# Graph network layers: edge list ahead of x, statistics by four tiles, compares shared, landings counted twelve back, rows weighted in pairs

### What does this kernel compute?

```python
h = relu(layernorm(x))
# two attention layers: 4 heads of 64 columns, then 1 head of 256; self loops added to the edges
h = h @ W;  e = leaky_relu(al_s[src] + al_d[dst], 0.2)
alpha = exp(e - segment_max(e, dst)[dst]);  alpha /= segment_sum(alpha, dst)[dst]
h = segment_sum(alpha * h[src], dst) + b        # relu between the layers
x = x + h
# edge network
h = relu(layernorm(x))
m1 = (h @ W_node + b_node)[src] * (dist @ W_dist + b_dist)
m2 = edge_h @ W_edge + b_edge
h = segment_sum(tanh(concat(m1, m2) @ W_comb), dst)
return x + h / norm(h)
```

### What does the change do?

The edge list's loads start after fewer presets, and ScalarE's queue loads the first weights, then waits for the last and source columns of the edge list, and only then loads x; the other weights are loaded behind the compares. Layer-norm statistics are computed in groups of four tiles, interleaved with the projection, in the first projection and in the last. VectorE makes six shares during the projection, and ScalarE the other ten after it, each in two passes: absolute difference from the key, then relu(1 - difference). The first fourteen operations of the tables that VectorE makes are moved, unchanged, into early_tables, with one that makes the negated key. find_starts runs as one piece ahead of the picks. The attention columns are stored on ScalarE's queue with a semaphore of their own. Landings are counted twelve gathers back (16 semaphores in place of 8). In the first layer one-hot and weighting take two steps at once, in eight buffers. Before find_starts four gathers are issued, not eight, and 36, not 32, before the node maxima.

```diff
 RING = BATCHES * TURN
-LANDING = 8
-BEHIND = 4
+LANDING = 16
+BEHIND = 12
 
 SPARE = 10
...
 
-FIRST_GATHERS = 8
-NOW_A, NOW_B = 32, 24
+FIRST_GATHERS = 4
+NOW_A, NOW_B = 36, 24
 
...
-EARLY_SHARES = 4
+
+EARLY_SHARES = 6
...
-        sp.wait_ge(rows_preset, 5)
+        sp.wait_ge(rows_preset, 1)
...
         for c in range(KEYS):
             last = dve.tensor_scalar(below[:, c, :], iota_f[0:KEY_ROWS, :], last_f[:, c:c + 1], None, ALU.is_gt)
+            if c < 2:
+                dve.wait_ge(ab_turned, c + 1)
+                dve.tensor_copy(ab_t[:, c, 0:2, :], ps_ab[c][:, 0:2, :]).then_inc(ab_kept, 1)
+                dve.tensor_copy(ab_t[0:EC - 2 * P, c, 2, :], ps_ab[c][0:EC - 2 * P, 2, :]).then_inc(ab_kept, 1)
+            elif c == 2:
+                dve.wait_ge(steps_ready, 1)
+                dve.tensor_copy(k.step_tile_p[:, :], ps_steps[0:VP, :]).then_inc(step_idx, 1)
         last.then_inc(below_ready, 1)
-        for n in range(2):
-            dve.wait_ge(ab_turned, n + 1)
-            dve.tensor_copy(ab_t[:, n, 0:2, :], ps_ab[n][:, 0:2, :]).then_inc(ab_kept, 1)
-            dve.tensor_copy(ab_t[0:EC - 2 * P, n, 2, :], ps_ab[n][0:EC - 2 * P, 2, :]).then_inc(ab_kept, 1)
-
-        dve.wait_ge(steps_ready, 1)
-        dve.tensor_copy(k.step_tile_p[:, :], ps_steps[0:VP, :]).then_inc(step_idx, 1)
+
+        early_tables(dve)
...
+    def compare_scalar(act, i):
+
+
+        if i == EARLY_SHARES or i % (SHARES // 4) == 0:
+            act.wait_ge(hot_in[i * 4 // SHARES], 32)
+        part = k.hot[0:HOT, i * SHARE * P:(i + 1) * SHARE * P]
+        away = k.step_ex[0:HOT, 0:SHARE * P // 2].bitcast(BF16)
+        act.wait_ge(k.key_ready, 1)
+        at_least(act, k.hot_rest, i - EARLY_SHARES)
+        act.activation(away, part, ACT.Abs, bias=k.minus_key[0:HOT, :]).then_inc(k.away_ready, 1)
+        act.wait_ge(k.away_ready, i - EARLY_SHARES + 1)
+        act.activation(part.bitcast(FP8), away, ACT.Relu, bias=1.0, scale=-1.0, saturate=False).then_inc(k.hot_rest, 1)
+
+    def find_starts(dve):
 
         link = links[0]
         node_b = bcast(node_f, [[1, NT], [0, TE]])
-        if part == 0:
-            dve.wait_ge(rows_in, 16 * NT)
-            link(dve.tensor_tensor(cmp, rows, node_b, ALU.is_lt))
-        elif part == 1:
-            link(dve.tensor_reduce(count, cmp, AX_X, ALU.add))
-        elif part == 2:
-            link(dve.tensor_tensor(cmp, rows, node_b, ALU.is_equal))
-        elif part == 3:
-            link(dve.tensor_reduce(has, cmp, AX_X, ALU.max))
-        else:
-            link(dve.scalar_tensor_tensor(start, node_tile_f, float(TE), count, ALU.mult, ALU.add))
-            link(dve.tensor_scalar(has, has, -float(SKIP), float(SKIP), ALU.mult, ALU.add))
-            dve.tensor_tensor(k.start_at[:, :], start, has, ALU.add).then_inc(k.start_ready, 1)
-
-    return tables_vector, rest_tensor, rest_vector, compare, find_starts
+        dve.wait_ge(rows_in, 16 * NT)
...
         act.wait_ge(preset, 1)
+        for c in range(2):
+            act.dma_start(k.w1[:, c, 0:H * (C + 1)].rearrange("p (h n) -> p h n", h=H)[:, :, 0:C],
+                          w1[c * P:(c + 1) * P, :].rearrange("p (h n) -> p h n", h=H)).then_inc(w1_in, 16)
+        for n, a in enumerate((att_s1, att_d1)):
+            act.dma_start(att[:, n, :], everywhere(a, D)).then_inc(w1_in, 16)
+        act.wait_ge(k.last_in, 16)
+        act.wait_ge(k.src_in, 16)
         for n in range(NT // GROUP):
             first, whole = GROUP * n, min(GROUP, NT - 1 - GROUP * n)
             act.dma_start(k.x[:, first:first + whole, :],
                           x[first * P:(first + whole) * P, :].rearrange("(i p) c -> p i c", p=P)
                           ).then_inc(k.x_in[n], 16)
         act.dma_start(k.x[0:NLAST, NT - 1, :], x[(NT - 1) * P:N, :]).then_inc(k.x_in[NT // GROUP - 1], 16)
-        for c in range(2):
-            act.dma_start(k.w1[:, c, 0:H * (C + 1)].rearrange("p (h n) -> p h n", h=H)[:, :, 0:C],
-                          w1[c * P:(c + 1) * P, :].rearrange("p (h n) -> p h n", h=H)).then_inc(w1_in, 16)
-        for n, a in enumerate((att_s1, att_d1)):
-            act.dma_start(att[:, n, :], everywhere(a, D)).then_inc(w1_in, 16)
+
+    def other_weights(act):
...
+    def prepare(dve, g):
+
+        for v in range(AT_ONCE * g, AT_ONCE * (g + 1)):
+            if x_ready and v % AT_ONCE == 0:
+                dve.wait_ge(x_ready[g], 32 if g == groups - 1 else 16)
+            if sums_in:
+                dve.wait_ge(scaled, v + 1)
+            dve.bn_stats(stats[:, v, :], x_in[:, v, :]).then_inc(stat_chain, 1)
+            if sums_in and v + 2 < NT:
+                add_sums(dve, v + 2)
+        dve.wait_ge(stat_chain, AT_ONCE * (g + 1))
+        for v in range(AT_ONCE * g, AT_ONCE * (g + 1)):
+            dve.bn_aggr(mv[:, v, :], stats[:, v, :]).then_inc(aggr, 1)
+
+    def add_sums(dve, v):
+        dve.scalar_tensor_tensor(x_in[:, v, :], k.nodes[:, v, 0:D], inv[:, v, :], x_in[:, v, :], ALU.mult,
+                                 ALU.add).then_inc(scaled, 1)
+
+    def finish(dve, g):
+        few = slice(AT_ONCE * g, AT_ONCE * (g + 1))
+        dve.wait_ge(root, g + 1)
+        links[0](dve.reciprocal(rstd[:, few], rstd[:, few]))
+        dve.scalar_tensor_tensor(shift[:, few], mv[:, few, 0], -1.0, rstd[:, few], ALU.mult, ALU.mult
+                                 ).then_inc(normed, 1)
...
+        if norm:
+            prepare(dve, 0)
+            prepare(dve, 1)
+            finish(dve, 0)
+            for g in range(groups):
+                if g + 2 < groups:
+                    prepare(dve, g + 2)
+                if g + 1 < groups:
+                    finish(dve, g + 1)
+                body(g)
+                if beside:
+                    beside(dve, g)
+        else:
+            rolled(dve, groups, body)
...
-        sp.wait_ge(stored, all_stored)
+        sp.wait_ge(alpha_out, 16)
...
-        if compare:
-            for i in range(EARLY_SHARES):
-                compare(dve, i)
+        if find_starts:
+            find_starts(dve)
...
-            share = EARLY_SHARES + g * G // SHARE
-            if compare and g * G % SHARE == 0 and share < SHARES:
-                compare(dve, share)
             dve.wait_ge(rows_read, g + 1)
             dve.tensor_reduce(as_t[:, :, g * G:(g + 1) * G].rearrange("p h g -> p g h"), pick[g % PICKS], AX_X,
                               ALU.max).then_inc(summed, 1)
-            if find_starts and g % PICKS == 1 and g < 5 * PICKS:
-                find_starts(dve, g // PICKS)
...
+    MSGS = 8 if H > 1 else SUMS
+    onehot = room.take(TE, [MSGS, P])
+    msg = (k.x[0:TE, 0:NT - 1, :].rearrange("p i c -> p (i c)")[:, 0:MSGS * cols].rearrange("p (s c) -> p s c", c=cols)
+           if H > 1 else None)
...
+                if H > 1:
+                    pool.wait_ge(msg_ready, (v - RING) // 2 + 1)
+                else:
+                    pool.wait_ge(summed, v + 1 - RING)
...
+                if H > 1 and s % 2 == 0:
+
+                    m = s % MSGS
+                    at_least(dve, summed, v + 2 - MSGS)
+                    dve.tensor_tensor(onehot[:, m:m + 2, :], bcast(k.iota_n[0:TE, :], [[0, 2], [1, P]]),
+                                      bcast(k.step_dst[:, bass.ds(v, 2)], [[1, 2], [0, P]]), ALU.is_equal)
+                    dve.wait_ge(rows.landed, v + 2)
+                    dve.tensor_tensor(msg[:, m:m + 2, :].rearrange("p s (h c) -> p (s h) c", h=H),
+                                      rows.pair(TURN * batch + s).rearrange("p (h c) -> p h c", c=D // H + 1),
+                                      bcast(step_ex[:, bass.ds(v, 2), :], [[1, 2 * H], [0, D // H + 1]]),
                                       ALU.mult).then_inc(msg_ready, 1)
...
+            def beside(dve, g):
+                if g == 2:
+                    tables(dve)
+                elif g < 4:
+                    for i in range(EARLY_SHARES // 3):
+                        compare(dve, EARLY_SHARES // 3 * (g - g // 3) + i)
+                if g == 3:
+                    rest_vector(dve)
+
+            def behind(act):
+                for i in range(EARLY_SHARES, SHARES):
+                    compare_scalar(act, i)
+                other_weights(act)
```

More of the change, by code:

```diff
@@ L240, in of, with pair @@
         return self.ring[:, bass.ds(slot, 1), :].rearrange("p a c -> p (a c)")
+    def pair(self, slot):
+        return self.ring[:, bass.ds(slot, 2), :].rearrange("p a c -> p (a c)")
 def prepare_edges(k, block, room, src, dst):
@@ L328, in prepare_edges @@
     k.hot_ready = k.sem("hot_ready")
+    k.hot_rest = k.sem("hot_rest")
+    k.key_ready = k.sem("key_ready")
+    k.away_ready = k.sem("away_ready")
     links = []
@@ L441, in rest_tensor, with early_tables @@
         pe.matmul(ps_flags[:, 1, :], rowflag4[:, 1, :], k.mirror[:, :], start=True, stop=True).then_inc(flag_turned, 1)
+    def early_tables(dve):
+        link = links[0]
+        dve.wait_ge(consts, 5)
+        link(dve.tensor_copy(part_f, part_i))
```

(127 more changed lines are left out.)

42 lines of the change are left out of this document (17 added, 25 removed).

### What did one profiled run look like?

How to read it: one execution, slowest core, us unless ns; L and a number is a source line. 1 busy time by engine, 2 the same in 40 slices (tenths; PEclk the granted TensorE clock), 3 DMA queues, 4 the chain that set the end, 5 groups by cost and what they waited for, 6 DMA issues and landing times. The chain is left out here.

```text
span 1713.1 us, 36071 instructions
## 1 busy us (share of the span) xinstructions
PE 1256.9 (73%) x7647; PEld 964.9 (56%) x7647; DVE 1147.7 (67%) x3224; ACT 497.3 (29%) x1434; POOL 1127.7 (66%) x1142
## 2 busy tenths in 40 slices
PE   2664079998887875619988887874497888888894
PEld 2464067775555544618766665652365666666673
DVE  7598588886666663426655554456586777777797
ACT  1300023332222212003332222220353444444454
POOL 4347777777777764576777776674177777777771
PEclk9788579999999977659998999896699999999997
DMA  7602358887777752329877777762276666666673
GB/s 201 189 18 73 85 168 243 237 238 205 201 201 203 210 142 63 89 73 269 236 211 207 211 212 204 208 186 65 91 232 186 193 192 187 191 190 190 187 224 97
DMA packets 252033, 300.13 MB, mean 175 GB/s; under 512 B 81796, under 2 KB 223476, under 8 KB 251263
## 3 DMA queue, kind: packets, MB, share of 16 engines
q1 hardware_dynamic: 197369, 180.58, 34.2%
q0 software_dynamic: 46800, 113.69, 25.4%
q10 hardware_dynamic: 7754, 4.71, 1.1%
HBM read 224.60 MB, written 74.59 MB: 175 GB/s over the span
## 5 line engine op out<-in xcount | busy, mean ns | idle before, releaser
L234 POOL DMA_INDIRECT ring<-atable_dram,step_src x336 | 342.9, 1021 | 146.7 <-DMA ring<-atable_dram,step_src 52.0
L234 POOL DMA_INDIRECT ring<-btable_dram,step_src x336 | 318.3, 947 | 130.2 <-DMA ring<-btable_dram,step_src 78.7
L1556 POOL DMA_INDIRECT ring<-node_dram,step_src x320 | 315.3, 985 | 112.6 <-issue 81.1
L1381 DVE TENSOR_TENSOR nodes<-bank,nodes 128x260 f32 (+1 forms) x672 | 285.2, 424 | 146.2 <-PE bank L1357 143.2
L1299 ACT ACTIVATE work<-bank 128x384 f32<-128x384 f32 x313 | 153.4, 490 | 533.0 <-PE bank L1341 530.3
L1357 PE MATMUL bank<-ring,work 128*128 (+1 forms) x672 | 212.7, 428 | 63.0 <-issue 44.6
L1357 PE MATMUL bank<-work 128*128 128x260 f32 x672 | 211.5, 422 | 56.7 <-DVE work L1393 55.8
L1606 PE MATMUL bank<-w_comb,ring 128*128 128x256 f32 x672 | 223.8, 417 | 0.2 <-ACT ring L1566 0.2
L1614 PE MATMUL bank<-ring 128*128 128x256 f32 x672 | 209.0, 394 | 0.4 <-ACT ring L1571 0.4
L1340 PE MATMUL bank<-w_edge_comb,work 128*128 128x256 f32 x626 | 195.9, 395 | 0.0
L1393 DVE TENSOR_TENSOR work<-ring,step_ex 128x260 f32 (+1 forms) x336 | 143.1, 426 | 66.2 <-POOLq L228 65.8
(11 more groups left out here) (229 smaller groups left out, 1770.7 us busy)
## 6 DMA issues: line engine op xcount, KB each, us to landing
ring<-parts_dram SPq DMA_DIRECT2D x336, 192.0 KB
parts_dram<-work SPq DMA_DIRECT2D x156, 384.0 KB
x_nodes<-in_edge_attr_dram SPq DMA_DIRECT2D x40, 256.0 KB
hot<-in_edge_attr_dram SPq DMA_DIRECT2D x38, 256.0 KB
ring<-atable_dram,step_src POOLq DMA_INDIRECT x336
ring<-btable_dram,step_src POOLq DMA_INDIRECT x336
ring<-node_dram,step_src POOLq DMA_INDIRECT x336
x_nodes<-in_edge_attr_dram SPq DMA_DIRECT2D x40, 128.0 KB
```

Source lines behind the costliest of these rows:

```text
L234: pool.indirect_dma_start(self.ring[:, v % RING, :], None, table_dram, bass.IndirectOffsetOnAxis(ap=k.step_src[:, v:v + 1], axis=0)).then_ ...
L1381: dve.tensor_tensor(to, ps[b], to, ALU.add).then_inc(added, 1)
L1556: pool.indirect_dma_start(node[:, v % RING, :], None, table_dram, bass.IndirectOffsetOnAxis(ap=k.step_src[:, v:v + 1], axis=0)).then_inc(n ...
```

### What were the times without the change?

| | |
|---|---|
| median of 3 runs | 1714.33 us |
| profiled execution, its time / its span | 1714.86 / 1713.1 us |
| PE, DVE, ACT, POOL busy | 73%, 67%, 29%, 66% |
| mean granted TensorE clock | 0.878 of full speed |
| DMA moved | 300.13 MB, mean 175 GB/s |
| first / second layer's gathers busy | 342.9 / 318.3 us, 336 each |
| edge network's gathers busy | 315.3 us, 320 |

### Did it help?

Change in run time: -5.0%.

The changed kernel takes 1629.23 us (median of 4 runs, 1627.74 to 1632.10), the kernel before 1713.88 us (4 runs, 1711.89 to 1719.13). The ratio is 0.9504, with a 95% interval of 0.9478 to 0.9529: 85 us saved. The profiled execution has a span of 1626.0 us.

A forecast was written before the change was run, and what follows sets the result against it. GpSimd's row transfers were taken to set the pace where the change acts. Gains of 15 + 11 + 5 + 25 + 10 + 5 + 3 = 74 us gave 1640 us, expected between 1608 and 1675.

The forecast's parts named there:

- GpSimd sets the pace of the message stages, and about 0.08 us a gather is real waiting: Both message stages: of 0.38 us idle a gather, 0.30 is issue; counting twelve back saves about 21 us in each layer.
- the weighting in pairs: First layer's messages: paired weighting saves VectorE time, which was not taken as the limit, so it gains nothing.
- the four rows fetched earlier: First layer's messages: four rows fetched before the stage were to add 5 us of gain.
- Twelve steps left over at the end cost 6 and 10 us: End of each message stage: twelve steps instead of four remain after the last gather, leaving net gains of 15 and 11 us.
- The search for starts ahead of the picks lets the scatters begin 30 us earlier, 25 us net: Before the first messages: scatters start about 30 us earlier relative to the projection's end, less 5 us for extra gathers.
- ScalarE needs 4.8 us for each of its ten shares of the compares and stays just ahead of the picks: Before the first messages: ScalarE's two passes take about 4.8 us a share, 48 us for ten, just ahead of the picks.
- The first projection ends 10 us earlier: First projection: the earlier edge list and statistics in groups were to end it some 10 us sooner.
- The last projection gains 5 us, the earlier attention columns 3: Last projection about 5 us shorter; attention columns coming earlier save 3 us.
- The edge network stays as it is: Edge network: the prediction gave it no term, so no gain or loss.

### Why was the prediction right, and where it was wrong?

The main cause of the 85 us: landings counted twelve gathers back instead of four, worth about 50 us (with that alone undone the kernel took 1681.66 us instead of 1629.23, a ratio to the kernel before of 0.9798 instead of 0.9504). 40 us of it lie in the two message stages, 28 in the second layer's and 12 in the first's. Beside it, the stretch from the first projection's end to the first message became 31 us shorter, 5 of them by the landings too, and eight stalls in the edge network went away, worth 23 to 25 us. The grouped statistics took 16 to 19 us back (1613.34 us without them). So the forecast of 1640 us was right on what limits the kernel, but that it came so near was luck: 25 us that nobody forecast stood in for 10 us forecast in the first projection, which became a loss of 16.

**GpSimd sets the pace of the message stages, and about 0.08 us a gather is real waiting.** Right for the second layer: 1.33 us a gather became 1.24, with the 0.30 us of issue alone left idle, and the count by itself gave 28 us where 21 were forecast before the cost of the last steps. In the first layer 1.37 us became 1.31, but only part of it is the landing: the count gave 12 us there. The rest goes with what the forecast put at nothing, the weighting in pairs, and with the four rows fetched earlier. In the kernel before GpSimd's gathers waited an estimated 8 us for VectorE to weight a row and free its slot (24.5 us in 56 waits, less 0.30 us of issue each); with pairs, and landings still counted four back, 2 us. So VectorE did limit that stage in part; how much the pairs alone gave isn't shown. As only the issue is left idle, more depth should have nothing to give; no run tried it.

**Twelve steps left over at the end cost 6 and 10 us.** Wrong, and this term was mis-sized: it measured about 1 us in the first layer and nothing in the second. The first and last start of the second layer's gathers and of the additions of both layers, the kernel before and then the changed one (view of one line's instructions: ns min/median/max, first and last start):

```profile
L234 POOL DMA_INDIRECT ring<-btable_dram,step_src x336: 940/946/1089, 688.4 to 1178.3; - x168
...
L1381 DVE TENSOR_TENSOR nodes<-bank,nodes x672: 412/426/433, 230.1 to 1184.7; 128x260 f32 x84, 128x257 f32 x84
```

```profile
L236 POOL DMA_INDIRECT ring<-btable_dram,step_src x336: 942/946/1215, 652.8 to 1116.3; - x168
...
L1435 DVE TENSOR_TENSOR nodes<-bank,nodes x672: 410/427/430, 215.5 to 1122.7; 128x260 f32 x84, 128x257 f32 x84
```

From the last gather to the last addition 6.4 us pass in both, and in the first layer 8.6 us where it was 7.4. Twelve steps aren't left over: when the last gather starts, seven additions remain in the first layer and four in the second, in either kernel. The first of the four, before and after:

```profile
1179.89 0.43 DVE L1381 TENSOR_TENSOR nodes<-bank,nodes 128x257 f32 x1 [1.10 <-PE bank L1357]
```

```profile
1117.75 0.43 DVE L1435 TENSOR_TENSOR nodes<-bank,nodes 128x257 f32 x1 [0.94 <-PE bank L1410]
```

So the additions do not fall behind by the number that the count is given; how GpSimd's queue gets the landings counted that early no row shows. The stage gains were therefore 22 and 27 us where 20 (with the rows fetched earlier) and 11 were forecast.

**The search for starts ahead of the picks lets the scatters begin 30 us earlier, 25 us net.** Right in its times: they start 13.8 us after the projection's end instead of 44.4, and the first message is 31 us nearer to it. The credit went to the wrong place. With the search left ahead of the picks and only the ten compares that ScalarE took over put back on VectorE, the first message came 13 us later behind the projection's end, so VectorE's work, and not the start of the scatters alone, bounds this stretch. With landings counted four back it came 5 us later. Some 13 us are left for the search and what else changed there, which no run undid alone. The forecast gave the compares no term of their own; that its 25 us came out is partly luck.

**ScalarE needs 4.8 us for each of its ten shares of the compares and stays just ahead of the picks.** Right: 2.43 + 2.34 us, and it is done 12 us before the picks end.

**The first projection ends 10 us earlier.** This step failed: it ended 16 us later, at 87.0 us. The edge list did come 6.5 us earlier. But statistics, deviations and compares now stand between groups of tiles in the queues of engines that each feed the next, and at every group the projection ran empty and started again. With all statistics ahead of it, and everything else kept, it ended at 75.7 us and the kernel took 1613.34 us. So grouping cost 11 of the 16 us. The other 5 us, from 70.6 to 75.7 us, are not shown; six compares and the edge list's tables stood inside the projection in that run too. Computing the statistics ahead lets TensorE start 4 us later (first tile stored at 38.5 against 34.4 us), but keeps it fed.

**The last projection gains 5 us, the earlier attention columns 3.** Neither came: 52.8 and 52.7 us; 127.0 and 129.1 us, which is no clear change, as this stretch took 125.7 to 129.2 us in the runs of kernels that differ elsewhere. In the last projection two things cancel: a wait of VectorE at the end of the second layer's block shrank from 7.6 to 1.3 us with the landings counted twelve back (with four back the stretch took 58.4 us), and grouping cost about as much (46.5 us with all statistics ahead). So grouping was a loss there too.

**The edge network stays as it is.** Implied by giving it no term, and wrong by 25 us. In the kernel before VectorE stopped for 6.4 to 7.0 us at each of eight passes of a loop of 290 instructions, while 40 extra instruction loads ran (51 against 11 in the edge network). The change altered VectorE's program ahead of that loop and so moved it. That the move is enough was shown: the kernel before with VectorE's program moved by 154 instructions, and nothing else changed, took 1691.82 us (ratio 0.9854), moved by 257 it took 1716.00 us, as at first. The changed kernel got eight such stalls when its program was moved by 68 instructions. The Trainium skill, "Runtime: NRT & Kernel Launch", section "Instruction fetch mechanics", says that most engines hold two 16 KiB blocks of instructions and that a taken branch to a block outside that window has to fetch it. The trace agrees in that each stall lies at a jump back and five extra loads go with it. The size differs, as 80 loads moved 0.66 MB, 8 KB each, and which places of the loop stall didn't follow from it.

### What carries over to other kernels?

Before pricing a wait, subtract the issue time that follows every such instruction: 0.30 us of the 0.38 idle here was issue, often under a DMA's name, and couldn't be saved; taking away the rest gave 40 us in the two message stages by the deeper count alone. Work put into the gaps of a pipeline must not stand in an engine's queue ahead of what feeds the next engine. And where an engine stops once a loop pass with "issue" as the reason, look at the instruction loads and move its program by a hundred instructions or so before looking for a wait.

### What did the runs show of the hardware?

- A loop of 290 VectorE instructions can stall at every jump back, 5.2 to 7.1 us each time, or never, depending on where it lies: in the kernel before, shifts of 0 and 257 instructions stalled and 154 didn't; in the changed kernel, a shift of 68 stalled and 0, 34, 102 and 116 didn't. Loads of instructions rise from about 40 to about 80, by five of 8 KB at each stall. Which place stalls couldn't be foretold from the built program.
- Such a stall costs less than its length: eight stalls of 53 us in all cost the edge network 23 us (463.3 against 439.9 us with the program moved). GpSimd went on with 3.09 us of gathers in each window of 4 us. Against that, TensorE's granted clock fell from 1.00 to 0.50 behind a stall in which it did 0.56 us of work in 4; over the whole edge network it was 0.92, and 0.98 with the program moved.
- An indirect gather of 128 rows occupies GpSimd for 0.95 us and is followed by 0.30 us, 1.25 us in all. The medians for rows of 128, 257 and 260 columns were 0.94 to 0.97 us in the two kernels, with means up to 1.02 us.
- With landings counted twelve gathers back the last additions were as close behind the gathers as with four: seven were left at the first layer's last gather and four at the second's, in either kernel.
